# Summing sixteen gathered rows on VectorE in one reduction instead of on GpSimd in four additions

## The chip, the cores and the metric

The kernel runs on one core of one Trainium2 chip. The metric is the time that the device needs for one execution, in microseconds; a measurement is the median of several runs. The profile shows one execution: what each engine did and when, from the first to the last instruction. Engines are TensorE (PE, and PEld for its weight loads), VectorE (DVE), ScalarE (ACT), GpSimd (POOL) and SyncE (SP).

## The reference

The network is an audio tower of four layers on 32 sequences of 128 tokens with 64 features. All that the change touches lies in the last step of the last layer, a product-key memory with eight heads:

```python
final_scores, pk_idx = jax.lax.top_k(score, FINAL_TOPK)          # the 16 best of 256 pairs of keys
final_indices = jnp.take_along_axis(index, pk_idx, axis=-1)
final_scores = jax.nn.softmax(final_scores, axis=-1)
...
k = jnp.einsum('bnhk,bnhkd->bnhd', kv_scores, keys_table[ind])   # 16 rows, weighted and summed
v = jnp.einsum('bnhk,bnhkd->bnhd', kv_scores, values_table[ind])
sim = jnp.einsum('bihd,bjhd->bhij', q, k)                        # causal attention over k and v follows
```

For each token and head, sixteen rows of a table of 4096 rows are weighted by a softmax and summed. A row holds 64 numbers of the values and 64 of the keys.

## The kernel before, in words

The layers ahead of the memory take the first 1720 us and are not touched. The memory is worked off in 64 units: eight heads times eight groups of four sequences. `some_units` is a loop of four passes with sixteen units each; a barrier of all engines ends each pass. `first_front` prepares the first unit ahead of the loop, `last_back` finishes the last one behind it.

In a unit, three of the four sequences are done densely: a matmul with the whole table, with weights that are zero outside the sixteen best. That goes in sixteen steps, p = 0 to 15. In each, TensorE spreads the scores of two chunks of the table (`pe_sum`, L1638), ScalarE takes their exponentials (L1726), VectorE masks them to weights (`dve_weights`, L1770), and TensorE multiplies with the table two steps later (L1652). Each engine has its own list of instructions, written out by hand by step: what stands at `if p == 8` is issued after that step's main instruction. An engine works off its list in order, and a wait for a semaphore holds all that stands behind it.

The fourth sequence is done by gathering. VectorE finds the row numbers over steps 1 to 8 (`dve_chosen_rows`; its first part, with the cast L1854 and the comparison L1855, at step 6, the second, which ends in L1863, at step 8) and the sixteen weights (L1869, step 8). GpSimd then gathers the sixteen rows by sixteen indirect DMAs (`pool_gather`, L1881) into one of the two halves of the tile `gathered`, for the next unit. In that next unit ScalarE multiplies two rows in each of steps 0 to 7 by their weights, in place (`act_scale_rows`, L1892, counted in `rows_scaled`). Then GpSimd adds eight rows to eight, four to four, two to two (L1904) and one to one (L1908) (`pool_sum_rows`), and TensorE turns the sum into the fourth sequence's place in the accumulator (`pe_turn_row_sum`, L1921, step 14). On GpSimd's list a unit is: `pool_front` (the next input and head weights), `pool_sum_rows`, `pool_gather`.

Other lines that the steps of the argument touch: `dve_split` at step 7 (L1949 and two of L1951), `dve_out` at step 13 (L1992, L1994, L1998), which frees a bank for TensorE's spread of the factor at step 14 (L1625), and the reduction L334 in the first layer, which sums five taps of a convolution that lie 64 numbers apart.

Of the kernel before, what the change touches and what calls it, by code (L numbers as in the profile page):

```python
# [24 lines left out]
ALU = mybir.AluOpType  # L25
ACT = mybir.ActivationFunctionType
AX = mybir.AxisListType
# [22 lines left out]
TOPK = 16  # L50
# [1498 lines left out]
class Memory3:  # L1549
# [21 lines left out]
             "exp16", "factor", "scores_split", "mixes_in_psum", "factor_spread", "mixes", "factor_copied",  # L1571
             "sum", "exp", "weights", "product", "kv", "kv_turned", "values", "masked", "attn_max", "attn_exp",
             "probs_turned", "probs_copied", "out", "out_added", "dve", "output_weights", "rows_chosen", "rows_summed",
             "rows_sum_turned", "rows_added", "rows_scaled") + tuple(f"row_{r}_gathered" for r in range(TOPK))

    def __init__(self, m, groups, heads):
        self.m, self.groups, self.heads = m, groups, heads
# [293 lines left out]
    def pool_gather(self, pool, u, place):  # L1871

        m, s = self.m, self.s
        pool.wait_ge(s["rows_chosen"], 2 * u + 1)
        if u:

            pool.wait_ge(s["rows_summed"], u)
        for r in range(TOPK):
            if u:
                pool.wait_ge(s[f"row_{r}_gathered"], 16 * u)  # L1880
            pool.indirect_dma_start(m.gathered[:, place, r, :], None, m.dram["table_rows"],  # L1881
                                    bass.IndirectOffsetOnAxis(m.rows[:, r:r + 1], 0)).then_inc(s[f"row_{r}_gathered"], 16)

# [7 lines left out]
            row = m.gathered[:, u % 2, r, :]  # L1891
            a.activation(row, row, ACT.Copy, scale=m.row_weights[:, r:r + 1]).then_inc(s["rows_scaled"], 1)  # L1892

    def pool_sum_rows(self, pool, u):

        m, s = self.m, self.s
        pool.wait_ge(s["rows_scaled"], TOPK * (u + 1))
        for step in range(4):
            n = TOPK >> step + 1
            if step:  # L1900
                pool.wait_ge(s["rows_added"], 3 * u + step)
            first, second = m.gathered[:, u % 2, 0:n, :], m.gathered[:, u % 2, n:2 * n, :]
            if n > 1:
                pool.tensor_tensor(first, first, second, ALU.add).then_inc(s["rows_added"], 1)  # L1904
            else:
                if u:
                    pool.wait_ge(s["rows_sum_turned"], u)
                pool.tensor_tensor(m.row_sum[:], first[:, 0, :], second[:, 0, :], ALU.add).then_inc(s["rows_summed"], 1)  # L1908

    def pool_end(self, pool, units):  # L1910

# [168 lines left out]
def some_units(nc, m, lay, j):  # L2080
# [4 lines left out]
    s = lay.s  # L2085
    groups, heads = lay.groups, lay.heads
    with nc.Block() as block:
        @block.sync
        def _(sp):
            for u in range(UNITS):  # L2090
                k = u + 1
                if k > 1:

                    sp.wait_ge(s["scores_in_psum"], k - 1)
                    sp.wait_ge(s["weights_split"], k - 1)
                sp.dma_start(m.front[:], m.dram["head"][(j * UNITS + u + 2) // groups, :, 0:256]).then_inc(s["weights_loaded"], 16)
                if k > 1:
                    sp.wait_ge(s["out"], k - 1)
                    sp.wait_ge(s["output_weights"], 16 * (k - 1))
                sp.dma_start(m.wo[:, u % 2, :], m.dram["head"][(j * UNITS + u) // groups, 0:F, 256:320]).then_inc(s["output_weights"], 16)  # L2100
                if u % GROUPS == 2:

                    table, head = (u // GROUPS + 1) % TABLES, j * TABLES + u // GROUPS + 1
                    if table == 0:
                        sp.wait_ge(s["product"], GROUPS * CHUNKS)
                    sp.dma_start(m.table[:, table, :], m.dram["table"][head % heads]).then_inc(m.table_loaded[table], 16)
# [59 lines left out]
        @block.gpsimd  # L2166
        def _(pool):
            for u in range(UNITS):
                other = (u + 1) % 2
                lay.pool_front(pool, u + 1, (j * UNITS + u + 2) % groups)  # L2170
                lay.pool_sum_rows(pool, u)
                lay.pool_gather(pool, u, other)
            lay.pool_end(pool, UNITS)

        @block.vector
        def _(v):
            for u in range(UNITS):
                k, other = u + 1, (u + 1) % 2
                for p in range(PAIRS):
                    lay.dve_weights(v, u, p)  # L2180
                    if p == 0:
                        lay.dve_candidates(v)
                    if p == 1:
                        lay.dve_best16(v, 0)
                        lay.dve_row_numbers(v, (u + 1) % GROUPS == 0)
                    if p == 2:
                        lay.dve_kv(v, k, other)
                    if p == 3:
                        lay.dve_best16(v, 1)
                        lay.dve_places(v, 0)  # L2190
                    if p == 4:
                        lay.dve_best16(v, 2)
                        lay.dve_floor(v, k)
                        lay.dve_places(v, 1)
                    if p == 5:
                        lay.dve_masked(v, k)
                        lay.dve_less_largest(v, other)
                    if p == 6:
                        lay.dve_attention_max(v, k)
                        lay.dve_less_threshold(v, other)  # L2200
                        lay.dve_chosen_rows(v, k, 0)
                    if p == 7:
                        lay.dve_split(v, k, other)
                    if p == 8:
                        lay.dve_chosen_rows(v, k, 1)
                        lay.dve_mixes(v)
                        lay.dve_factor(v, k)
                        lay.dve_row_weights(v, k)
                    if p in (9, 10):
                        lay.dve_first8(v, k, u % 2, p - 9)  # L2210
                    if p == 12:
                        lay.dve_key_numbers(v, u % 2, 0)
                    if p in (11, 12):
                        lay.dve_strike8(v, u % 2, p - 11)
                    if p == 13:
                        lay.dve_out(v, k, (j * UNITS + (u + groups - 1)) % groups)
                    if p in (14, 15):
                        lay.dve_second8(v, p - 14)
                    if p == 15:
                        lay.dve_key_numbers(v, u % 2, 1)  # L2220
# [227 lines left out]
```

## Time and profile before

| what | value |
|---|---|
| median of 3 runs | 4321.06 us (4314.0 to 4326.56) |
| the profiled execution | 4309.56 us, span of its instructions 4307.8 us |
| TensorE, VectorE busy | 3562.9 us (83%), 3417.1 us (79%) |
| ScalarE, GpSimd busy | 2207.4 us (51%), 1482.9 us (34%) |
| in the 2516 us of the loop over units: VectorE, TensorE | 2290.42 us, 2116.75 us |

Busy time is that of all instructions of an engine, an average over stages with different limits. A timeline lists an engine's instructions in order with start, duration and, in brackets, the idle time ahead and what ended it; several like ones in a row are one line with their count. An instruction's duration includes time in which it is held.

### The profile page before, as it was taken

To read this page: it belongs to the slowest core of one execution; us is meant where nothing else is said; L and a number is where in the kernel's file an instruction comes from. 1 tells how busy PE (TensorE), PEld (TensorE's weight loads), DVE (VectorE), ACT (ScalarE), POOL (GpSimd) and SP (SyncE) were. 2 spreads that over 40 slices of the span, in tenths; PEclk is the share of its full clock that TensorE was granted. 3 is DMA by queue.
4 is the path that set the end of the run, shared out by engine and by line. 5 is a ranking of instruction groups with operands and counts; after the bars stand their busy time and mean duration, and the time that the engine had idled before them with its cause. 6 is when DMAs were issued, how large, how long until landed. Compare 5 with 4: busy or idle time off the path is not lost. (4 is left out here: it accounts for less than half of the span.)

```text
span 4307.8 us, 58111 instructions
## 1 busy us (share of the span) xinstructions
PE 3562.9 (83%) x17882; PEld 2189.1 (51%) x17882; DVE 3417.1 (79%) x10431; ACT 2207.4 (51%) x4733; POOL 1482.9 (34%) x1565
## 2 busy tenths in 40 slices
PE   3687979898989888588888788888788887888886
PEld 2455555555555554355555455555455554555554
DVE  5475766667575755799999899998889998999996
ACT  3234343433434341466666566665556665666664
POOL 0000000000000000466555555656455565555654
PEclk9888979798988888799999999999999999999998
DMA  4000000000000000111111111111111111111112
GB/s 119 6 1 7 1 7 1 7 1 7 1 7 7 1 7 14 36 54 33 51 31 29 53 31 30 53 33 32 47 32 31 50 33 34 46 32 33 54 31 35
DMA packets 56666, 120.35 MB, mean 28 GB/s; under 512 B 27520, under 2 KB 35968, under 8 KB 53888
## 3 DMA queue, kind: packets, MB, share of 16 engines
q0 software_dynamic: 33280, 68.22, 6.5%
q1 hardware_dynamic: 22896, 46.15, 3.6%
q8 instruction: 162, 2.65, 0.3%
q14 instruction: 184, 1.51, 0.1%
q10 hardware_dynamic: 144, 1.82, 0.1%
HBM read 115.06 MB, written 1.05 MB: 27 GB/s over the span
## 5 line engine op out<-in xcount | busy, mean ns | idle before, releaser
L1652 PE MATMUL ps<-wts,table 128*128 128x384 f32 x4096 | 1536.6, 499 | 0.0
L1726 ACT ACTIVATE exps<-ps,shift 128x768 f32<-128x768 f32 x1024 | 921.8, 900 | 970.6 <-PE ps L1638 945.0
L1881 POOL DMA_INDIRECT gathered<-table_rows_dram,rows x1040 | 993.3, 955 | 547.8 <-issue 295.9
L1770 DVE SCALAR_TENSOR_TENSOR wts<-ps,exps 128x768 f32<-128x768 f32 x1024 | 979.3, 956 | 187.3 <-DVE top L1793 55.3
L1652 PEld LDWEIGHTS ps<-wts,table 128*128 128x128 f32 x4096 | 773.9, 196 | 357.4 <-issue 31.4
L1638 PE MATMUL ps<-mixes,sel 128*128 128x384 f16 x2048 | 519.8, 337 | 338.1 <-DVE wts L1770 286.7
L2419 POOL IOTA order<- 128x54 int32 x1 | 0.2, 167 | 1715.4 <-PEq L2403 1715.4
L1904 POOL TENSOR_TENSOR gathered<-gathered 128x1024 f32<-128x1024 f32 (+2 forms) x192 | 337.8, 1759 | 487.2 <-ACT gathered L1892 477.2
L1090 PE MATMUL ps<-path,tree_w 128*128 128x512 f16 x2040 | 485.2, 389 | 1.7 <-ACT path L1216 1.1
L1638 PEld LDWEIGHTS ps<-mixes,sel 128*128 128x128 f16 x2048 | 168.0, 101 | 619.4 <-DVE wts L1770 430.1
L1892 ACT ACTIVATE gathered<-gathered,row_weights 128x128 f32<-128x128 f32 x1024 | 349.8, 392 | 0.0
L1090 PEld LDWEIGHTS ps<-path,tree_w 128*128 128x128 f16 x2040 | 200.6, 101 | 238.3 <-issue 20.7
L1269 DVE TENSOR_TENSOR path<-path,turn 128x2048 f16<-128x2048 f16 x224 | 268.3, 1222 | 43.4 <-PE ps L1090 38.3
L618 DVE TENSOR_TENSOR room<-room,ps 128x512 f32<-128x512 f32 x96 | 66.0, 687 | 137.1 <-PE ps L507 137.1
L845 ACT ACTIVATE room<-ps,l2max 128x128 f32<-128x128 f32 x256 | 90.2, 369 | 103.4 <-DVE l2max L885 103.4
L1664 PE MATMUL ps<-wo,kvT 64*128 64x64 f32 x520 | 72.6, 280 | 84.6 <-DVE kvT L1975 84.6
L1854 DVE CAST places<-places 128x16 f32<-128x16 uint32 x65 | 139.4, 2145 | 2.2
L512 PE MATMUL ps<-packed,room 128*128 128x64 f32 x768 | 128.0, 326 | 0.0
L512 PEld LDWEIGHTS ps<-packed,room 128*128 128x128 f32 x768 | 115.8, 234 | 21.5 <-issue 21.5
L1664 PEld LDWEIGHTS ps<-wo,kvT 64*128 64x128 f32 x520 | 63.5, 189 | 124.3 <-DVE kvT L1975 123.2
L1228 ACT ACTIVATE product<-ps 128x512 f32<-128x512 f32 x64 | 37.3, 596 | 151.8 <-PE ps L1090 151.7
L568 ACT ACTIVATE room<-ps,packed 128x512 f32<-128x512 f32 x96 | 65.9, 687 | 92.5 <-PE ps L500 92.4
(301 smaller groups left out, 5699.0 us busy)
## 6 DMA issues: line engine op xcount, KB each, us to landing
table<-table_dram SPq DMA_DIRECT2D x9, 2048.0 KB, 8.6
gathered<-table_rows_dram,rows POOLq DMA_INDIRECT x1040, 2.5
front<-head_dram SPq DMA_DIRECT2D x66, 128.0 KB, 2.1
path<-tree_w_dram SPq DMA_DIRECT2D x16, 512.0 KB, 8.4
room<-win_dram SPq DMA_DIRECT2D x9, 640.0 KB, 3.9
path<-wide_dram SPq DMA_DIRECT2D x1, 1920.0 KB, 12.1
packed<-pack_dram ACTq DMA_DIRECT2D x1, 1774.0 KB, 12.3
wo<-head_dram SPq DMA_DIRECT2D x64, 16.0 KB
```

What stands on the lines that cost most here:

```text
L512: last = pe.matmul(m.ps[:, 2, b * F:(b + 1) * F], act[:, u, b * T:(b + 1) * T], w2[:, u * F:(u + 1) * F], start=False, stop=u == units - 1 ...
L1090: return pe.matmul(m.ps[:, bank[d], :], m.tree_w[:, place, :], m.path[:, path, :], start=first, stop=last)
L1269: ins = v.tensor_tensor(m.path[:, slots(kind, level, at), :], m.path[:, parents, :], spread(m.turn[:, level[-1], :], 1, n), ALU.mult)
L1638: ins = pe.matmul(m.ps[:, c % 4, 0:NDENSE], m.sel[:, e * 128:(e + 1) * 128], m.mixes[:, u % 2, c // SELECTORS, :], start=True, stop=True)
L1652: pe.matmul(m.ps[:, 4 + u % 2, 0:NDENSE], m.table[:, table, c * 128:(c + 1) * 128], m.wts[:, (u * CHUNKS + c) % RING, :], start=c == 0, st ...
L1664: pe.matmul(m.ps[:, 6, b * F:(b + 1) * F], m.kvT[0:F, at], m.wo[:, other, :], start=True, stop=True)
L1726: a.activation(m.exps[:, at, :], m.ps[:, at, 0:NDENSE], ACT.Exp, bias=m.shift[:, 0:1]).then_inc(s["exp"], 1)
L1770: v.scalar_tensor_tensor(m.wts[:, at, :], m.ps[:, sums, 0:NDENSE], 0.0, m.exps[:, sums, :], ALU.is_ge, ALU.mult).then_inc(s["weights"], 1)
L1854: self.link(v, v.tensor_copy(m.places32[:], m.places[:]))
L1881: pool.indirect_dma_start(m.gathered[:, place, r, :], None, m.dram["table_rows"], bass.IndirectOffsetOnAxis(m.rows[:, r:r + 1], 0)).then_i ...
L1892: a.activation(row, row, ACT.Copy, scale=m.row_weights[:, r:r + 1]).then_inc(s["rows_scaled"], 1)
L1904: pool.tensor_tensor(first, first, second, ALU.add).then_inc(s["rows_added"], 1)
```

## The change

GpSimd's four additions go, and with them the semaphore that linked them. VectorE sums the sixteen rows in one reduction at step 13, ahead of `dve_out`, reading `gathered` with the row as the innermost index: the sixteen numbers of a sum lie 128 numbers (512 bytes) apart. It waits for the sixteen scalings and for the previous sum to be turned. On GpSimd, the gathers of a unit wait once for the previous unit's scalings, and no longer one by one for the previous gather of the same row.

```diff
@@ pool_gather
             pool.wait_ge(s["rows_summed"], u)
+
+            pool.wait_ge(s["rows_scaled"], TOPK * u)
         for r in range(TOPK):
-            if u:
-                pool.wait_ge(s[f"row_{r}_gathered"], 16 * u)
             pool.indirect_dma_start(m.gathered[:, place, r, :], None, m.dram["table_rows"],
                                     bass.IndirectOffsetOnAxis(m.rows[:, r:r + 1], 0)).then_inc(s[f"row_{r}_gathered"], 16)
...
-    def pool_sum_rows(self, pool, u):
-
-        m, s = self.m, self.s
-        pool.wait_ge(s["rows_scaled"], TOPK * (u + 1))
-        for step in range(4):
-            n = TOPK >> step + 1
-            if step:
-                pool.wait_ge(s["rows_added"], 3 * u + step)
-            first, second = m.gathered[:, u % 2, 0:n, :], m.gathered[:, u % 2, n:2 * n, :]
-            if n > 1:
-                pool.tensor_tensor(first, first, second, ALU.add).then_inc(s["rows_added"], 1)
-            else:
-                if u:
-                    pool.wait_ge(s["rows_sum_turned"], u)
-                pool.tensor_tensor(m.row_sum[:], first[:, 0, :], second[:, 0, :], ALU.add).then_inc(s["rows_summed"], 1)
+    def dve_sum_rows(self, v, u):
+        m, s = self.m, self.s
+        v.wait_ge(s["rows_scaled"], TOPK * (u + 1))
+        if u:
+            v.wait_ge(s["rows_sum_turned"], u)
+        v.tensor_reduce(m.row_sum[:], m.gathered[:, u % 2].rearrange("p r f -> p f r"), AX.X, ALU.add).then_inc(s["rows_summed"], 1)
...
@@ some_units, gpsimd
                 lay.pool_front(pool, u + 1, (j * UNITS + u + 2) % groups)
-                lay.pool_sum_rows(pool, u)
                 lay.pool_gather(pool, u, other)
...
@@ some_units, vector
                         lay.dve_row_weights(v, k)
+                    if p == 13:
+                        lay.dve_sum_rows(v, u)
                     if p in (9, 10):
```

## Rows read from the trace of the kernel before

**Rows 1.** Windows: start:end, length, busy PE, PEld, DVE, ACT, POOL; clock, DMA.
```profile
1762.00:4278.00 2516.00, 2116.75 (x9856) 1279.75 (x9856) 2290.42 (x7368) 1551.09 (x3136) 1459.76 (x1533) 0.97 0.14 38
...
3064.79:3103.20 38.41, 32.10 (x157) 19.57 (x155) 35.73 (x116) 24.26 (x50) 22.90 (x25) 1.00 0.25 82
```

**Rows 2.** One of the page's costliest groups: count, busy us, mean ns, idle before.
```profile
L1854 DVE CAST places<-places 128x16 f32<-128x16 uint32 x65 | 139.4, 2145 | 2.2
```

**Rows 3.** Timeline of VectorE, steps six to eight of a unit: start, duration.
```profile
3041.12 2.21 DVE L1854 CAST places<-places 128x16 f32<-128x16 uint32 x1
...
3045.34 0.43 DVE L1949 TENSOR_SCALAR split<-sc 128x384 f16<-128x384 f32 x1
3045.80 1.30 DVE L1951 SCALAR_TENSOR_TENSOR split<-sc,split 128x192 f16<-128x192 f32 x2
3047.14 0.96 DVE L1770 SCALAR_TENSOR_TENSOR wts<-ps,exps 128x768 f32<-128x768 f32 x1
```

**Rows 4.** Timeline of GpSimd in the same unit.
```profile
3040.92 5.44 POOL L1904 TENSOR_TENSOR gathered<-gathered 128x1024 f32<-128x1024 f32 x3 [16.15 <-ACT gathered L1892]
```

**Rows 5.** Timeline of VectorE in the first front, where GpSimd adds nothing.
```profile
1741.71 0.36 DVE L1949 TENSOR_SCALAR split<-sc 128x384 f16<-128x384 f32 x1
1742.10 0.63 DVE L1951 SCALAR_TENSOR_TENSOR split<-sc,split 128x192 f16<-128x192 f32 x2
```

**Rows 6.** Timelines of VectorE and GpSimd in one odd unit.
```profile
3160.09 0.17 DVE L1854 CAST places<-places 128x16 f32<-128x16 uint32 x1
...
3162.26 1.52 DVE L1949 TENSOR_SCALAR split<-sc 128x384 f16<-128x384 f32 x1
...
3160.45 5.26 POOL L1904 TENSOR_TENSOR gathered<-gathered 128x1024 f32<-128x1024 f32 x3 [11.22 <-ACT gathered L1892]
```

**Rows 7.** Timelines of ScalarE (step eight) and TensorE (steps nine and ten).
```profile
3041.93 0.90 ACT L1726 ACTIVATE exps<-ps,shift 128x768 f32<-128x768 f32 x1 [0.18 <-PE ps L1638]
...
3045.48 0.50 PE L1638 MATMUL ps<-mixes,sel 128*128 128x384 f16 x2 [2.30 <-DVE wts L1770]
...
3048.15 0.50 PE L1638 MATMUL ps<-mixes,sel 128*128 128x384 f16 x2 [0.89 <-DVE wts L1770]
```

**Rows 8.** Timeline of GpSimd: a gather of the first front.
```profile
1743.58 0.94 POOL L1881 DMA_INDIRECT gathered<-table_rows_dram,rows  x1 [0.30 <-issue]
```

**Rows 9.** Timeline of all engines, steps thirteen to fifteen of a unit.
```profile
3058.44 0.96 DVE L1770 SCALAR_TENSOR_TENSOR wts<-ps,exps 128x768 f32<-128x768 f32 x1
...
3059.31 0.17 DVE L1992 RECIPROCAL arec<-asum 128x4 f32<-128x4 f32 x1
...
3059.51 0.42 DVE L1994 TENSOR_TENSOR outw<-ps,arec 128x256 f32<-128x256 f32 x1
...
3060.05 0.94 PEld L1625 LDWEIGHTS ps<-packed,factor 128*128 128x128 f32 x6 [0.15 <-issue]
...
3060.35 0.83 PE L1625 MATMUL ps<-packed,factor 128*128 128x128 f32 x6
...
3062.76 0.96 DVE L1770 SCALAR_TENSOR_TENSOR wts<-ps,exps 128x768 f32<-128x768 f32 x1 [0.86 <-DVE top L1793]
```

**Rows 10.** Groups of VectorE by line and shape: count, busy us, mean ns, idle.
```profile
L1862 DVE TENSOR_REDUCE rows<-chosen 128x16 f32<-128x864 f32 x65 | 68.5, 1053 | 2.2
...
L1986 DVE TENSOR_REDUCE amax<-msk 128x4 f32<-128x512 f32 x65 | 43.8, 674 | 0.0
...
L334 DVE TENSOR_REDUCE front_n<-room 128x256 f32<-128x1280 f32 x8 | 18.7, 2342 | 0.0
...
L1966 DVE TENSOR_REDUCE sum<-e 128x4 f32<-128x64 f32 x65 | 13.2, 203 | 0.0
...
L1306 DVE TENSOR_REDUCE turns<-path 128x4 f16<-128x256 f32 x8 | 3.4, 420 | 0.3
```

**Rows 11.** Timelines of VectorE and GpSimd at the end of a pass.
```profile
3010.60 0.22 DVE L1828 FIND_INDEX8 key_numbers<-top,rest 128x8 uint32<-128x64 f32 x1
...
3015.52 0.94 POOL L1881 DMA_INDIRECT gathered<-table_rows_dram,rows  x1 [0.30 <-issue]
```

More of the change, by code:

```diff
@@ L1573 @@
              "probs_turned", "probs_copied", "out", "out_added", "dve", "output_weights", "rows_chosen", "rows_summed",
-             "rows_sum_turned", "rows_added", "rows_scaled") + tuple(f"row_{r}_gathered" for r in range(TOPK))
+             "rows_sum_turned", "rows_scaled") + tuple(f"row_{r}_gathered" for r in range(TOPK))
     def __init__(self, m, groups, heads):
```

## Prediction

> **What bounds the kernel now.** I read the windows by stage first. The loop over the 64 units runs from 1762 to 4278 us, 2516 of the 4307.8 us of the span, and VectorE is busy for 2290 of them (91%), TensorE for 2117, ScalarE for 1551, GpSimd for 1460 [rows 1]. So a microsecond put on VectorE's queue in a unit, or taken off it, moves the end unless a wait swallows it. The costliest groups come second. GpSimd's additions hold up no one directly: three of a unit's four are through at 3046.4, and TensorE turns the sum in step fourteen, near 3061 [rows 4, 9]. What stands out is a VectorE row that can't be right by its size: L1854 casts 16 numbers per partition and takes 2145 ns on average [rows 2]. The timelines of the two engines in one unit explain it. GpSimd's first addition starts at 3040.92; the cast starts 0.2 us later and lasts 2.21 us [rows 3, 4]. Three more VectorE instructions lie under the later additions: L1949 with 0.43 us and the two of L1951 with 1.30 us [rows 3]. In the first front, where GpSimd adds nothing, these three take 0.36 and 0.63 us [rows 5]. One unit of the 64 is a natural experiment: there the cast starts 0.36 us before the first addition and takes 0.17 us, and L1949 behind it takes 1.52 us [rows 6]. The hold moved with the additions, so the additions cause it.
>
> **What is taken away.** Per unit the cast gives back 2.21 - 0.17 = 2.04 us, L1949 0.43 - 0.36 = 0.07, L1951 1.30 - 0.63 = 0.67: together S = 2.78 us at steps six and seven. Does it arrive? TensorE's sum of step nine waits 2.30 us for the weights of step seven, which come 2.04 earlier: 0.26 of its wait is left. The sum of step ten waits 0.89 us for the weights of step eight, which come 2.78 earlier behind a TensorE that is 2.04 earlier: 0.89 - 0.74 = 0.15 left. From step eleven all moves alike [rows 7]. The exponential for step eight ends at 3042.83, and its weights would start at 3047.14 - 2.78 = 3044.36 [rows 3, 7]. So all of S counts, 64 x 2.78 = 177.9 us, with little to spare. GpSimd's additions themselves free no one else.
>
> The sixteen waits ahead of the gathers cost nothing: without them (first front) and with them (last unit of a pass) the gap between two gathers is 0.30 us [rows 8, 11]. Before the first gather GpSimd still waits for the row numbers of step eight, which come last; the two waits behind it, on the previous unit's sum and scalings, were met in the unit before. Behind them on GpSimd's queue are the sixteen gathers and then the next unit's front, in the same order as now, and all of them move with step eight. No DMA is added or moved past another.
>
> **What is added.** VectorE waits at step thirteen for the sixteen scalings and for the previous sum to be turned. Both are long met: GpSimd's first addition at 3040.92 already waited for the same scalings, step thirteen comes at 3058, and the previous sum is turned in the unit before [rows 4, 9]. Behind the wait stand `dve_out` and the weights of steps fourteen and fifteen, and TensorE's spread waits for `dve_out`; they come later by the operation alone. So the price is that of one reduction of 128x2048 f32, in which neighbours of a sum lie 512 bytes apart, with 128 results. The trace has no such row; I bound it. Reductions over neighbouring numbers: 512 take 674 ns and 64 take 203, with 4 results each, so 471 / 448 = 1.051 ns a number and 136 ns fixed; 864 with 16 results take 1053, so 9 ns for 12 more results, 0.8 ns each. A reduction that steps 8 bytes (L1306, 256 numbers, 420 ns) lies 15 ns off this line [rows 10]. So the lower bound is 2048 x 1.051 + 136 + 128 x 0.8 = 2.39 us. L334 is the one reduction with far steps: five numbers 256 bytes apart, 1280 in all, 256 results, 2342 ns where the line gives 1686 with its results [rows 10]. Per number it is (2342 - 136) / 1280 = 1.72 ns, which makes 2048 x 1.72 + 136 = 3.66 us; with 0.8 ns a result taken out first it is 1.56 ns and 3.44 us. Laying all excess over 1.051 ns, 861 ns, on the four far steps of each five gives 0.84 ns a step, and 2048 x 1.051 + 136 + 1920 x 0.84 = 3.90 us, the upper bound. I take R = 3.55 us, midway between the two readings of L334, since the new operation is like it in what is odd about it.
>
> Two pages of the Trainium skill pull apart here. VectorE: DVE Perf Modes (section on the TRN2 errata) costs an SBUF operation at 58 cycles and one cycle a number, however it steps; by it R is 2106 / 0.96 = 2.19 us, an estimate, and the change would win some 57 us. SBUF — State Buffer (section Door 1: The DMA port swizzle) has lines of 16 bytes, with a penalty where each access goes to a new one. The trace sides with the second: the table's figure for L334 is 1.39 us.
>
> In line, the reduction costs a little less than R. The next instruction there starts 0.09 us before the one ahead has ended [rows 9]; two extra waits I put at 0.04, about the gap of linked instructions. Behind it, the wait before the weights of step fifteen (0.86 us) could swallow some. That wait ends with a chain from L1994: TensorE's spread of the factor, the turning of the sum, the sums of step fifteen, ScalarE's exponential. Loading for the spread starts 0.12 us after L1994, so it hangs on it already, and its matmul 0.42 us after it, held by TensorE's own queue [rows 9]. With L1994 later, the matmul can follow at about 0.29, so 0.13 us is swallowed, and the rest of the 0.86 moves along. In line: R - 0.05 - 0.13 = R - 0.18 = 3.37 us.
>
> At the end of each pass of sixteen units VectorE's last instruction ends at 3010.8, GpSimd's last gather at 3016.5, and the next pass starts after that [rows 11]. There the reduction is hidden, while S is kept, as the gathers start from step eight. So it counts in 60 of 64 units; if that cover were gone, 4 x 3.37 = 13 us more.
>
> Sum: 60 x 3.37 - 177.9 = 202.2 - 177.9 = 24.3 us slower. The profiled execution took 4309.6 us (span 4307.8 and 1.8 around it), so 4333.9 for one like it; it lies 11.5 below the median of the runs, 4321.06, and the prediction for the median is 4345.4.
>
> **The rivals.** (1) Steps cost nothing on this pattern: R = 2.39, 60 x 2.21 - 177.9 = -45 us, 4276 us. If L334's excess belongs to its results (861 / 256 = 3.4 ns each), R is about 2.71 and the change wins 26 us, 4295. For it: the 8-byte reduction pays nothing, and L334 differs also in its short sums of five. Against it: results cost no such sum in L1862, and short sums no more in L1306. It decides below R = 177.9 / 60 + 0.18 = 3.15 us, where the sign turns. (2) Cover lost: TensorE or ScalarE holds steps nine to eleven back once VectorE is earlier; the margins of 0.15 and 0.26 are thin. Losing 0.7 of S costs 45 us more, 4390. (3) The change does not do what it says for VectorE: the cast and L1951 are slow for another reason, S is nothing, and the time is 4321 + 202 = 4523. The first front and the odd unit speak against it [rows 5, 6]. (4) Steps of 512 bytes cost more than those of 256, R above 3.90: from 4366 on.
>
> **How the numbers follow.** Forecast (R from 3.36 to 3.90): 0.52. Between (R from 2.93 to 3.36): 0.15, which is less than 13 us, or 0.3%, either way, about what a measurement of this kernel can tell from no change. Rival 1 (R below 2.93): 0.23. Rival 4: 0.05, rival 2: 0.03, rival 3: 0.02. Faster 0.23; same 0.15 and a little of the forecast's lower edge, 0.17; slower 0.60. The range reaches from rival 1 (4272) to a little past the upper bound of R (4372), and leaves out rivals 2 and 3, most of 4 and the very cheapest reductions.
>
> **What would show it.** L1854 near 0.17 us in every unit, L1949 0.36, the pair of L1951 0.63; no L1904 or L1908; a new reduction in each unit, 3.4 to 3.7 us long, at step thirteen; the wait before step fifteen still some 0.7 us; the wait of TensorE before step nine near 0.3; units 38.4 + 0.6 = 39.0 us apart [rows 1]. A reduction below 3.15 us turns the sign. A cast still at 2 us, or a new wait of GpSimd before its gathers, would break the reasoning itself.

## The result, and the profile after

| what | before | after |
|---|---|---|
| median | 4320.32 us (4 runs beside those of after) | 4445.82 us (4443.83 to 4450.17, 4 runs) |
| ratio to before, with 95% interval | 1 | 1.0292 [1.0274, 1.0310] |
| span of the profiled execution | 4307.8 us | 4442.0 us |
| a unit in the middle of a pass | 38.40 us | 40.96 us |

The change costs 125.5 us where 24.3 were predicted; the time lies above the range. The windows answer to [rows 1]: the loop is 134 us longer, VectorE is only 73 us busier in it, and TensorE, which was given no new work there, is 70 us busier at a clock of 0.95 instead of 0.97. The second line is one unit.

```profile
1762.00:4412.00 2650.00, 2187.22 (x9834) 1302.63 (x9834) 2363.07 (x7456) 1545.12 (x3135) 1098.16 (x1284) 0.95 0.13 36
...
1979.44:2020.40 40.96, 34.18 (x156) 20.44 (x155) 36.92 (x116) 24.18 (x50) 17.09 (x21) 0.96 0.12 30
```

The costliest groups (count, busy us, mean ns, idle before) hold the new reduction, and TensorE's spread L1625, which now waits 192 us for `dve_out` behind it:

```profile
L1899 DVE TENSOR_REDUCE row_sum<-gathered 128x128 f32<-128x2048 f32 x64 | 231.1, 3611 | 0.0
L1625 PE MATMUL ps<-packed,factor 128*128 128x128 f32 x390 | 60.2, 292 | 191.9 <-DVE outw L1985 191.9
```

VectorE's timeline in the units around 2000 to 2040 us. The first two lines are the weights of steps twelve and thirteen, then the reduction, then the weights of step fifteen. L1799 and L1803 stand behind step zero of the next unit. The last three answer to [rows 3]; L1940 and L1942 are the L1949 and L1951 of before.

```profile
2007.84 0.96 DVE L1770 SCALAR_TENSOR_TENSOR wts<-ps,exps 128x768 f32<-128x768 f32 x1 [0.99 <-DVE rest L1786]
...
2010.72 0.96 DVE L1770 SCALAR_TENSOR_TENSOR wts<-ps,exps 128x768 f32<-128x768 f32 x1 [0.62 <-DVE rest L1786]
2011.60 3.60 DVE L1899 TENSOR_REDUCE row_sum<-gathered 128x128 f32<-128x2048 f32 x1
...
2018.37 0.96 DVE L1770 SCALAR_TENSOR_TENSOR wts<-ps,exps 128x768 f32<-128x768 f32 x1 [0.67 <-DVE top L1793]
...
2021.28 0.67 DVE L1799 TENSOR_TENSOR topd<-top 128x128 f32<-128x128 f32 x1
2021.98 0.76 DVE L1803 TENSOR_TENSOR cand<-topd 128x64 f32<-128x64 f32 x5
...
2035.63 0.17 DVE L1854 CAST places<-places 128x16 f32<-128x16 uint32 x1
...
2037.81 0.35 DVE L1940 TENSOR_SCALAR split<-sc 128x384 f16<-128x384 f32 x1
2038.19 0.63 DVE L1942 SCALAR_TENSOR_TENSOR split<-sc,split 128x192 f16<-128x192 f32 x2
```

Both halves of the forecast stand there: the cast at 0.17, the pair at 0.63, the reduction at 3.60. Two things stand there that weren't forecast: waits of 0.99 and 0.62 us ahead of the weights of steps twelve and thirteen, and L1799 at 0.67 us, which took 0.28 before.

**The waits** come from TensorE's clock. TensorE's timeline in the same unit: the first two lines are the sums of steps nine and ten, whose waits were 2.30 and 0.89 us before [rows 7]; the third is the sum of step eleven behind a wait of 1.99 us, then come the products and sums that VectorE waits for.

```profile
1996.98 0.50 PE L1638 MATMUL ps<-mixes,sel 128*128 128x384 f16 x2 [0.27 <-DVE wts L1770]
...
1998.90 0.50 PE L1638 MATMUL ps<-mixes,sel 128*128 128x384 f16 x2
...
2003.11 0.50 PE L1638 MATMUL ps<-mixes,sel 128*128 128x384 f16 x2 [1.99 <-DVE wts L1770]
2003.45 2.08 PE L1652 MATMUL ps<-wts,table 128*128 128x384 f32 x4
...
2005.97 0.85 PE L1638 MATMUL ps<-mixes,sel 128*128 128x384 f16 x2
...
2009.53 1.45 PE L1652 MATMUL ps<-wts,table 128*128 128x384 f32 x4
```

ScalarE's exponential of step twelve starts as that step's sum ends, and VectorE's weights of step twelve (2007.84) as the exponential ends. The bracket in VectorE's own line names VectorE's last operation, which was done 0.99 us earlier.

```profile
2006.85 0.90 ACT L1726 ACTIVATE exps<-ps,shift 128x768 f32<-128x768 f32 x1 [1.82 <-PE ps L1638]
```

Windows of 2 us there; the third number from the end is the granted clock, 1.00 for 2.4 GHz and 0.50 for 1.2 GHz:

```profile
2002.00:2004.00 2.00, 0.89 (x4) 0.66 (x5) 1.97 (x8) 0.35 (x1) 1.39 (x3) 1.00 0.12 33
2004.00:2006.00 2.00, 2.00 (x10) 1.11 (x9) 1.97 (x7) 1.03 (x2) 1.69 (x2) 0.53 0.25 66
2006.00:2008.00 2.00, 2.00 (x7) 1.31 (x6) 1.01 (x10) 1.15 (x2) 1.39 (x3) 0.61 0.13 33
2008.00:2010.00 2.00, 2.00 (x14) 1.62 (x13) 1.97 (x13) 0.71 (x2) 1.61 (x2) 1.00 0.25 70
```

For 3.4 us the clock is at its lower level, TensorE is busy all the while and late, and VectorE waits for it. I call this a fall. The trace of after has 63 inside the units: 46 start 24 to 25 us after a unit's step zero, as here, and 17 start 34 to 38 us after it, by the wait of about 3 us for `dve_out`.

Falls aren't new. The kernel before has 33, and 30 of them start 18 to 21 us after step zero, in steps nine and ten, where TensorE waits 2.3 us for the weights behind the held cast [rows 7]. Its timeline in another unit, step nine first:

```profile
2170.20 0.50 PE L1638 MATMUL ps<-mixes,sel 128*128 128x384 f16 x2 [2.29 <-DVE wts L1770]
2170.53 1.97 PE L1652 MATMUL ps<-wts,table 128*128 128x384 f32 x4
2172.88 0.82 PE L1638 MATMUL ps<-mixes,sel 128*128 128x384 f16 x2 [0.37 <-DVE wts L1770]
2173.49 2.08 PE L1652 MATMUL ps<-wts,table 128*128 128x384 f32 x4
...
2177.10 0.50 PE L1638 MATMUL ps<-mixes,sel 128*128 128x384 f16 x2 [1.09 <-DVE wts L1770]
```

The clock there, in a window of 2 us:

```profile
2172.00:2174.00 2.00, 1.63 (x4) 0.79 (x4) 1.97 (x3) 0.27 (x1) 0.00 (x0) 0.50 0.00 0
```

There the slow matmuls only eat into TensorE's next waits, 0.37 and 1.09 us here where a unit without a fall has 0.89 [rows 7] and 2.00. VectorE loses nothing: most units with a fall and most without one take the same 38.40 us. After, the fall comes later, behind step eleven, where TensorE has no wait left.

**L1799** meets GpSimd's front. GpSimd's timeline: the last gather of a unit, then the front for the next.

```profile
2020.22 0.94 POOL L1881 DMA_INDIRECT gathered<-table_rows_dram,rows  x1 [0.30 <-issue]
2021.16 0.63 POOL L1748 COPY x<-input_all 128x512 f16<-128x512 f16 x1
2021.75 0.59 POOL L1750 TENSOR_SCALAR scaled<-front 128x128 f32<-128x128 f32 x1
```

The front starts 0.76 us after the next step zero (2020.40), and L1799 at 2021.28 lies under it. Before, it started 5.7 us after (2080.02 against 2074.30). The gathers start 2.3 us earlier in the unit, since step eight does (S less the 0.49 us by which L1799 and L1803 are longer), and the unit is 2.6 us longer; their own 20 us haven't changed.

### The profile page after: what moved, and what is told of

The parts are those of the page before. It is cut to its first block and busy times, and to the rows that moved or that the text cites. A ratio compares the mean times of both kernels' runs of the same rounds, so it can differ in the third digit from the quotient of the medians.

```text
span 4442.0 us, 57919 instructions
## 1 busy us (share of the span) xinstructions
PE 3649.9 (82%) x17882; PEld 2221.2 (50%) x17882; DVE 3488.6 (79%) x10495; ACT 2203.5 (50%) x4733; POOL 1114.3 (25%) x1309
## 5 line engine op out<-in xcount | busy, mean ns | idle before, releaser
L1652 PE MATMUL ps<-wts,table 128*128 128x384 f32 x4096 | 1566.7, 507 | 0.0
L1652 PEld LDWEIGHTS ps<-wts,table 128*128 128x128 f32 x4096 | 788.3, 199 | 366.4 <-issue 47.0
L1638 PE MATMUL ps<-mixes,sel 128*128 128x384 f16 x2048 | 530.0, 343 | 201.5 <-DVE wts L1770 158.6
L1899 DVE TENSOR_REDUCE row_sum<-gathered 128x128 f32<-128x2048 f32 x64 | 231.1, 3611 | 0.0
L1625 PE MATMUL ps<-packed,factor 128*128 128x128 f32 x390 | 60.2, 292 | 191.9 <-DVE outw L1985 191.9
L1625 PEld LDWEIGHTS ps<-packed,factor 128*128 128x128 f32 x390 | 49.3, 192 | 229.4 <-issue 229.4
L1228 ACT ACTIVATE product<-ps 128x512 f32<-128x512 f32 x64 | 37.3, 596 | 153.6 <-PE ps L1090 153.5
```

Of the source, the lines that this page charges most:

```text
L1625: last = pe.matmul(m.ps[:, 7, at], m.factor[:, b:b + 1].to_broadcast([128, 128]), m.w["ident"], start=True, stop=True)
L1638: ins = pe.matmul(m.ps[:, c % 4, 0:NDENSE], m.sel[:, e * 128:(e + 1) * 128], m.mixes[:, u % 2, c // SELECTORS, :], start=True, stop=True)
L1652: pe.matmul(m.ps[:, 4 + u % 2, 0:NDENSE], m.table[:, table, c * 128:(c + 1) * 128], m.wts[:, (u * CHUNKS + c) % RING, :], start=c == 0, st ...
L1899: v.tensor_reduce(m.row_sum[:], m.gathered[:, u % 2].rearrange("p r f -> p f r"), AX.X, ALU.add).then_inc(s["rows_summed"], 1)
```

## The experiments

The expectations call the theories by letters: A, the falls come from TensorE's idle in step fourteen, which the reduction makes; B, they come from elsewhere; C, GpSimd's front holds L1799 and L1803; D, falls come behind TensorE's long waits, cost nothing where it has waits left afterwards, and S took away the place where it had.

**Does step fourteen's idle bring the falls?** The reduction holds `dve_out` back, and TensorE waits 3 us there. Sixteen matmuls, whose result is never read, keep it at work; none of the kernel's own work is left out.

```diff
+    def pe_fill(self, pe, u, n):
+        for i in range(n):
+            pe.matmul(m.ps[:, 4 + (u + 1) % 2, 0:NDENSE], m.sel[:, 0:128], m.mixes[:, u % 2, 0, :], start=True, stop=True)
...
                     if p == 14:
+                        lay.pe_fill(pe, u, 16)
                         lay.pe_spread_factor(pe, k)
```

> The changed kernel, with sixteen extra matmuls (128x384, f16, result never read) on TensorE in step fourteen, ahead of the wait for VectorE's L1985, where TensorE sat idle for 2.96 us. Theory A (in the changed kernel TensorE's granted clock falls to its lower level for 3.4 us in each unit because of that idle stretch; where the fall lands, in steps eleven and twelve, TensorE is last, and VectorE waits 1.6 us more in steps twelve and thirteen): the falls vanish, the waits before steps twelve and thirteen vanish, a unit takes 39.4 to 39.6 us in place of 40.96, the kernel some 4355 us. Rival B (the waits come from the longer unit or from the reduction's reads, not from the idle stretch): no gain, 4440 to 4460 us, a unit still 41 us.

Measured: 4441.13 us, ratio 1.0290 [1.0257, 1.0323], units of 40.97 us. One of TensorE's waits (total us, times, longest), in after:

```profile
PE ps L1625 <- DVE outw L1985: 174.1, 58, 3.1
```

The same wait with the matmuls in its place:

```profile
PE ps L1630 <- DVE outw L1990: 25.6, 58, 0.6
```

That idle is gone and the time is the same. Now all 55 falls inside the units lie behind step eleven's wait of 1.99 us: closing one place only sent them to the other. Theory A, with step fourteen's idle as the cause, is refuted. The time is the one that rival B expected; whether for B's reasons, the longer unit or the reduction's reads, the next run shows.

**What does the reduction's length cost?** Two of the sixteen rows are summed; fourteen are left out.

```diff
-        v.tensor_reduce(m.row_sum[:], m.gathered[:, u % 2].rearrange("p r f -> p f r"), ...
+        v.tensor_reduce(m.row_sum[:], m.gathered[:, u % 2, 0:2].rearrange("p r f -> p f r"), ...
```

> The changed kernel with a reduction over two of the sixteen rows, 256 numbers in place of 2048: fourteen rows are left out of the sum. It shows what the removal of GpSimd's additions is worth by itself. If all of S = 2.78 us a unit arrives, as the prediction has it: a unit takes 38.40 - 2.78 + 0.35 = 36.0 us, the kernel 4320 - 178 + 60 x 0.35 = 4163 us. If TensorE or ScalarE is next late (the prediction's second rival): 4190 to 4250 us, with new waits before steps nine to thirteen.

Measured: 4237.60 us (2 runs), ratio 0.9816 [0.9773, 0.9859]. A unit without a fall takes 35.73 us, one with a fall 37.3 to 37.8, and six with two falls 40.95. So S arrives whole, and falls take part of it back, some 75 us against the time expected if all of it stayed. They come in units that are mostly 3 to 5 us shorter than those of after, and with an eighth of the reduction's reads: neither its length nor its reads nor the longer unit makes them.

The reduction itself is a second measurement of what far steps cost:

```profile
L1899 DVE TENSOR_REDUCE row_sum<-gathered 128x128 f32<-128x256 f32 x64 | 26.5, 414 | 0.0
```

Its two rows lie 512 bytes apart as well, and its 256 numbers take 414 ns, nearly what the prediction's line through the reductions over neighbours gives for them, 256 x 1.051 + 136 = 405 ns. With sixteen rows it is (3611 - 136) / 2048 = 1.70 ns a number. So a far step isn't dear by itself; what comes in between two rows and sixteen, no run here shows.

**Does the place in step thirteen matter?** The reduction goes behind `dve_out`, and the sum is turned a step later.

```diff
                     if p == 13:
-                        lay.dve_sum_rows(v, u)
                         lay.dve_out(...)
+                        lay.dve_sum_rows(v, u)
...
-                    if p == 14:
+                    if p == 15:
                         lay.pe_turn_row_sum(pe, u)
```

> The changed kernel with the reduction behind dve_out in step thirteen, and TensorE's turning of the sum in step fifteen, behind its products: TensorE need not wait for the reduction to spread the factor. Theory A: its idle time in a unit is cut in two pieces and shrinks, the clock falls in few units or none, and the wait of 0.67 us before step fifteen goes as well: a unit of some 38.8 us, 4445 - 62 x (1.45 + 0.67) = 4314 us. Rival B: only the 0.67 us goes, 4400 us or more.

Measured: 4402.34 us, ratio 1.0195 [1.0162, 1.0228]. The wait before step fifteen is gone; units take 39.1 us without a fall and mostly 40.1 to 40.7 with one, and 49 falls are left. The place is worth some 42 us, but the falls stay, at 1.0 to 1.6 us each, as B had it.

**Does GpSimd's front hold L1799?** The front is issued between the eighth and the ninth gather.

```diff
         for r in range(TOPK):
+            if r == 8 and between:
+                between()
             pool.indirect_dma_start(...)
```

> The changed kernel with the next unit's front on GpSimd issued after eight of the sixteen gathers in place of after all of them. In the changed kernel the front runs beside step zero of the next unit, and L1799 takes 0.66 us in place of 0.28, the five of L1803 0.76 in place of 0.66. Theory C (the front's four operations hold these VectorE operations): both come back, 0.49 us a unit, 4445 - 31 = 4414 us; if the clock's falls follow the unit's length so that a unit stays near 40.96 us, less than that, 4430 to 4445 us. If C is wrong, L1799 stays at 0.66 us.

Measured: 4390.81 us, ratio 1.0172 [1.0140, 1.0204]. L1799 over the same stretch of time, in after (count, busy us, mean ns):

```profile
L1799 DVE TENSOR_TENSOR topd<-top 128x128 f32<-128x128 f32 x59 | 31.8, 539 | 0.0
```

And with the front between the gathers:

```profile
L1799 DVE TENSOR_TENSOR topd<-top 128x128 f32<-128x128 f32 x60 | 17.1, 285 | 0.0
```

The hold is gone with the front. Units without a fall take 38.95 us, which is the prediction's 39.0; with one, 40.2. The time is 23 us under the expected 4414: 43 falls are left instead of 63, and most of them have moved to step fourteen. That the front's place also changes where the falls lie hadn't been expected.

**Does a fall cost nothing where TensorE has waits left?** The same reduction, at the end of step six, so that step nine's wait comes back.

```diff
                     if p == 6:
                         lay.dve_chosen_rows(v, k, 0)
+                        lay.dve_sum_rows(v, u)
...
-                    if p == 13:
-                        lay.dve_sum_rows(v, u)
```

> The changed kernel with the same reduction at the end of step six in place of step thirteen. Theory D, which takes the place of A: the clock's falls of 3.4 us were there before the change too, each behind an idle stretch of TensorE of 2 us or more; in the kernel before they came behind the wait of step nine (2.3 us, which the held cast made) and were swallowed by the waits of steps ten and eleven; the change took that wait away, so that the falls come behind the wait of step eleven, where TensorE has no wait left to swallow them. With the reduction in step six the wait of step nine is back (some 3.8 us): the falls come there and cost little, and the front of GpSimd no longer meets L1799. A unit of 38.4 - 2.78 + 3.56 = 39.2 us, 64 x 0.8 = 50 us more than before, 4370 us. If the place of the reduction makes no difference: 4440 us or more.

Measured: 4358.95 us, ratio 1.0091 [1.0063, 1.0120]. TensorE's timeline in one unit, from step nine:

```profile
2188.56 0.82 PE L1638 MATMUL ps<-mixes,sel 128*128 128x384 f16 x2 [3.78 <-DVE wts L1770]
2189.18 2.77 PE L1652 MATMUL ps<-wts,table 128*128 128x384 f32 x4
2191.74 0.85 PE L1638 MATMUL ps<-mixes,sel 128*128 128x384 f16 x2
```

The clock there:

```profile
2189.00:2191.00 2.00, 2.00 (x5) 1.19 (x4) 1.97 (x4) 0.90 (x1) 0.00 (x0) 0.50 0.00 0
2191.00:2193.00 2.00, 2.00 (x5) 0.96 (x4) 1.93 (x6) 0.38 (x1) 0.03 (x1) 0.50 0.00 0
```

This unit has a fall twice as long as those of after, and takes 39.21 us; a unit of this kernel without any takes 39.13. VectorE has no wait in it between steps five and fifteen. There are 60 falls inside the units, nearly as many as after has, and they cost next to nothing (some 0.1 us each): the place decides, not the number. The time is 11 us under the expected 4370.

**Do the falls go if TensorE has work in both places?** Eleven such matmuls ahead of step eleven's sums, and the sixteen of step fourteen.

```diff
                 for p in range(PAIRS):
+                    if p == 11:
+                        lay.pe_fill(pe, u, 11)
                     for c in (2 * p, 2 * p + 1):
                         lay.pe_sum(pe, u, c)
```

> The changed kernel with extra matmuls (result never read) in both of TensorE's long idle stretches: eleven ahead of the sums of step eleven and sixteen ahead of the spread in step fourteen. Theory D: no idle stretch of 2 us is left in steps nine to fifteen, so the falls vanish from most units, the waits before steps twelve and thirteen go, a unit takes 39.5 us, the kernel some 4355 us. If the falls do not hang on idle stretches at all: no gain, 4440 us.

Measured: 4371.95 us, ratio 1.0123 [1.0095, 1.0150], 74 us less than after, with more work. No fall is left inside a unit, and the waits before steps twelve and thirteen are gone. The loop's windows have the clock at 0.99; the four spells left lie at the ends of the passes.

```profile
1762.00:4341.00 2579.00, 2369.35 (x11576) 1416.60 (x11577) 2376.84 (x7443) 1546.05 (x3136) 1094.26 (x1284) 0.99 0.14 37
```

It misses the expected 4355 by 17 us, of which some 8 are the units, 39.63 us in place of 39.5; the rest isn't accounted for. The front still meets VectorE here (the five of L1803 take 1.10 us in one unit, 0.66 before).

**Is the stepping the price of the reduction?** At step six, four additions over whole rows (eight to eight, four to four, and so on) in its place.

```diff
-        v.tensor_reduce(m.row_sum[:], ...)
+        for step in range(4):
+            n = TOPK >> step + 1
+            ...
+            v.tensor_tensor(first, first, second, ALU.add)
```

> As the kernel with the reduction in step six, but VectorE sums in four contiguous additions (1024, 512, 256 and 128 numbers), by rows of like size 1.22 + 0.69 + 0.42 + 0.29 = 2.6 us, in place of one strided reduction of 3.61 us. If the strided steps are what makes the reduction dear: a unit of 38.4 - 2.78 + 2.6 = 38.2 us, 4308 us, equal to the kernel before or a little under it. If the additions are held by GpSimd's gathers or by each other's waits: 4330 us or more.

Measured: 4306.27 us, ratio 0.9973 [0.9955, 0.9990]. VectorE's groups by shape:

```profile
L1905 DVE TENSOR_TENSOR gathered<-gathered 128x1024 f32<-128x1024 f32 x62 | 75.9, 1224 | 2.2
L1905 DVE TENSOR_TENSOR gathered<-gathered 128x512 f32<-128x512 f32 x62 | 42.9, 692 | 2.1
L1905 DVE TENSOR_TENSOR gathered<-gathered 128x256 f32<-128x256 f32 x62 | 26.4, 425 | 2.1
L1907 DVE TENSOR_TENSOR row_sum<-gathered 128x128 f32<-128x128 f32 x62 | 18.1, 292 | 2.1
```

Four operations take 2.63 us where the one takes 3.61. At the same step of the same engine, that is 53 us of the whole: from slower to a little faster than before, as expected (4308). It fits with stepping through sixteen rows as the price, though the two differ in more than that, and two rows paid nothing for their steps.

**Could the additions stay on GpSimd, away from the cast?** The kernel before, with the additions behind the fourth gather, the front behind the twelfth, and ScalarE's scalings a step later.

```diff
+                between = {4: lambda: lay.pool_sum_rows(pool, u)}
+                if u + 1 < UNITS:
+                    between[12] = lambda: lay.pool_front(pool, u + 2, ...)
+                lay.pool_gather(pool, u, other, between)
```

> The kernel before, with GpSimd's four additions moved behind the first four gathers of the unit (VectorE's steps eleven to thirteen, whose operations read one tile of SBUF each, where the cast and L1951 of steps six and seven were held), its front behind the twelfth gather, and ScalarE's scalings one step later. No work is added to VectorE. If the hold of 2.78 us hangs on the meeting of the additions with the cast and L1951: these take 0.17 and 0.63 us, a unit 36 to 37.8 us depending on the clock's falls, the kernel 4190 to 4280 us. If the additions hold other VectorE work instead, or ScalarE waits for the later rows: 4300 us or more.

Measured: 4225.08 us, ratio 0.9788 [0.9752, 0.9824], inside the wide expectation. The cast and L1951 are free there too (0.17 and 0.63 us), so S is had without a reduction on VectorE. Units take 35.62 us without a fall, 38.40 - 2.78, and 37.3 to 37.7 with one; 39 falls lie inside the units. Three things were moved at once here, and what each is worth wasn't measured apart.

**Do the parts add up to the prediction?** After, with both fills and the front between the gathers (the edits above together).

> The changed kernel with both repairs at once: eleven matmuls ahead of the sums of step eleven and sixteen in step fourteen, whose result is never read, and GpSimd's front behind the eighth gather. If the loss beyond the predicted 24 us is the clock's falls plus the front's meeting with L1799 and L1803 and nothing else (theory D with C), the parts add up: no fall inside a unit, L1799 near 0.28, L1803 near 0.19, units 39.0 to 39.2 us (38.40 - 2.78 + 3.61 - 0.18 = 39.05), and the time is 4340 to 4350 against 4319 before, which is what was predicted. If the two costs overlap (the front's hold is what lets TensorE's idle grow, say), one repair takes the other's gain with it and the time stays near the 4372 of the run with the matmuls alone.

Measured: 4333.56 us (7 runs), ratio 1.0043 [1.0029, 1.0057], 18.5 us above the 4315.02 beside it. No fall inside a unit; L1799 and the reduction:

```profile
2036.19 3.69 DVE L1906 TENSOR_REDUCE row_sum<-gathered 128x128 f32<-128x2048 f32 x1
...
2043.05 0.96 DVE L1775 SCALAR_TENSOR_TENSOR wts<-ps,exps 128x768 f32<-128x768 f32 x1 [0.66 <-DVE top L1798]
...
2045.96 0.28 DVE L1804 TENSOR_TENSOR topd<-top 128x128 f32<-128x128 f32 x1
```

One unit's window, 39.00 us at a clock of 1.00:

```profile
2006.08:2045.08 39.00, 36.71 (x183) 22.09 (x182) 36.51 (x116) 24.15 (x50) 17.09 (x21) 1.00 0.11 32
```

The expected 4340 to 4350 was missed by 6 us on the cheap side; the rival's 4372 is refuted. With the two repairs the units are those predicted.

**And the best of both?** The kernel of the moved additions, with eleven matmuls ahead of step eleven's sums and eight ahead of the attention scores in step three.

```diff
                     if p == 3:
+                        lay.pe_fill(pe, u, 8, 6)
                         lay.pe_attention_scores(pe, k, ...)
```

> The kernel before with GpSimd's additions behind the fourth gather and its front behind the twelfth, and with matmuls whose result is never read ahead of TensorE's two waits behind which the clock fell there: eleven ahead of the sums of step eleven, eight ahead of the attention scores in step three. Theory D: the falls go, all units take the 35.6 to 35.8 us of those without a fall, and the time is 4150 to 4180 against 4225 with the additions moved alone. Rival: the falls move to the next longest idle of TensorE or the matmuls delay its list, and the time is 4215 or more.

Measured: 4161.35 us, ratio 0.9637 [0.9621, 0.9653]. The falls inside the units are gone and nearly all units take 35.73 us. It beats both kernels: 154 us under before, 284 under after. D's expectation of 4150 to 4180 held.

## Why the prediction was wrong, step by step

The account, as differences of the ratios by about 4318 us: from after to both fills, 1.0292 - 1.0123, is 73 us for the falls; from there to the front between the gathers, 1.0123 - 1.0043, 35 us for the front; what is left, 0.0043, is 19 us and answers to the predicted 24.3. Together 126, as measured. How the 107 us of the two losses are shared out depends on the order: with the front moved first, 1.0292 - 1.0172, it is 52 us, since 20 falls go with it and most of the others move, and the fills are then worth 56.

- **What bounds the kernel, and what holds the cast**: right. L1854 is at 0.17 us, the pair at 0.63, in every unit looked at, and rival 3 is refuted.
- **S = 2.78 us**: right in size, since units without a fall take 35.62 us when VectorE has no reduction. "So all of S counts", worked out from the margins of TensorE's waits at steps nine and ten, with "From step eleven all moves alike", is the step that failed. It added durations at the clock of the stretch it read, 1.00. Those waits weren't only margin: they were also where a slower TensorE could catch up. S used them up as worked out (step nine's is 0.27 us now, step ten's is gone); the falls now come behind TensorE's next idle, 1.99 us before step eleven, where nothing swallows them. Some 1.4 us of a unit are lost so: 40.96 us against 39.53 in the middle one of the five units of after without a fall, which take 39.2 to 40.1. Rival 2 had the direction, a TensorE that holds VectorE back, but for steps nine to eleven, at 45 us, by a thin margin alone, and with a chance of 0.03; it came true at steps twelve and thirteen, by the clock's falls, which the rival doesn't have, and costs 56 to 73.
- **GpSimd's queue**: "in the same order as now, and all of them move with step eight" is the second step that failed. The order is as it says; what failed is that the move was taken to cost nothing. By the prediction's own numbers the front moves 2.78 us earlier in a unit and the unit grows by 0.6, so from 5.7 us after step zero to 2.3, up against L1803: with both fills it starts 2.2 us after in one unit, and L1803 takes 1.10 us there. In after, where the falls make the unit longer still, it starts 0.76 us after and meets L1799. The loss is 35 to 52 us. Whom the moved instructions meet was not looked up. The Trainium skill, SBUF — State Buffer (section Who interferes with whom), says that a VectorE instruction with two SBUF inputs contends with a GpSimd instruction that reads SBUF; L1799 is such a one, and the trace agrees, with 0.28 us alone and 0.67 under the front.
- **The waits ahead of the gathers, and the new wait of VectorE**: right. The gaps are 0.30 us as in [rows 8], and nothing stands ahead of the reduction but the step's weights.
- **R = 3.55 us**: 3.61 measured, a miss of 0.06, or 4 us in all, above the midpoint and inside the bounds of 2.39 and 3.90. L334, with five numbers to a sum, was the right row to go by for sixteen, and rival 1 is refuted. But none of the ways in which the excess was laid out, on each far step (0.84 ns) or on each result (0.8 or 3.4 ns), holds for the reduction of two rows, which has 128 of both and lies 9 ns off the line of the neighbours; nor does the penalty for each new line of 16 bytes, with which the prediction has the trace side. That sixteen numbers to a sum cost as much each as five do was not known, and in that the hit is luck. By the estimate that the prediction takes from the Trainium skill, VectorE: DVE Perf Modes (section on the TRN2 errata), 2.19 us, the change would have been called a gain; the measured 3.61 decides against it.
- **In line 3.37 us**: right within 0.04 where nothing disturbs it. Units without a fall and with the front moved take 38.95 us, and 38.95 - 38.40 + 2.78 = 3.33; with both fills as well 39.00, so 3.38. The wait before step fifteen was 0.86 [rows 9] and is 0.67. The 0.29 us at which TensorE's matmul was to follow L1994 stood on no row; it is 0.15 in after, at 2015.89 behind 2015.74.
- **The pass ends**: right in the main. There a unit and the barrier together took 52.49 us and take 50.16, which is 2.33 of the 2.78, so the reduction is hidden there.
- **The sum**: right for the kernel that has none of the two losses, 18.5 us against 24.3; wrong for this one by 101 us, of which the falls are the larger part in either order. The range was too narrow at its slow end because both losses were mechanisms, priced at nothing or at 3 in 100, and not sizes.

The Trainium skill, TensorE: Matmul & The Clock Gate (Part 1: The HAM clock gate), calls the lower level the default, which activity lifts. The runs agree: with matmuls in the idle places, no fall is left inside a unit in any of three kernels, where the same kernels without them had 63, 43 and 39.

## What to carry to other kernels

A saving that lets one engine come earlier takes away another engine's waits, and with them the room in which that one recovers from its slow stretches: look at the granted clock beside the timeline, list where it falls in the kernel before, and ask which waits swallow it now and whether the change removes them. When a queue moves as a whole, go through every instruction on it and look up what it will then lie beside on the other engines, not only what it waits for. And where a hold is the trouble, moving the work that holds may be worth more than moving it to another engine: the additions between the gathers gave 2.1%, with TensorE kept at work 3.6%.

## What the runs showed that was not expected

- A fall doesn't follow from the length of the idle ahead alone. In the kernel before, TensorE waits 2.00 us before step eleven too, at 3052 us, and runs at 1.00 behind it; in after, falls come behind 1.99 us in 46 of the 64 units, and with the front between the gathers, behind the same wait, in 7. With the reduction at step six, a wait of 3.78 us was followed by a fall in one unit and by none in another. What decides is left open; so why step eleven's wait brings falls in after and hardly any before is open too. The runs only show that falls come behind such waits and that filling them with matmuls removes them.
- Extra work made the kernel faster: 27 matmuls in a unit, whose result nobody reads, took 74 us off.
- The hold between the engines goes both ways. GpSimd's addition of 512 numbers, over the loop, in the kernel before and then with the additions between the gathers:

```profile
L1904 POOL TENSOR_TENSOR gathered<-gathered 128x512 f32<-128x512 f32 x64 | 138.0, 2156 | 5.0
```

```profile
L1906 POOL TENSOR_TENSOR gathered<-gathered 128x512 f32<-128x512 f32 x64 | 81.2, 1269 | 5.0
```

- The reduction takes 3.61 us in after, 3.61 at step six, and 3.67 to 3.69 in the three kernels with matmuls in step fourteen. Why was not tried.
